# Interleaving eight channels in the line buffers of a two-axis Toeplitz stage

**Profiler page.** The page is one execution under the profiler, slowest core; times in us unless marked ns, Lnnn a source line. Parts: engine busy times, 40 slices in busy tenths (PEclk is TensorE's granted clock), DMA queues, the critical chain, the costliest instruction groups (busy, mean ns, idle before and its releaser), DMA issues.

```text
span 204.9 us, 5174 instructions
## 1 busy us (share of the span) xinstructions
PE 178.6 (87%) x2173; PEld 148.7 (73%) x2173; DVE 150.3 (73%) x307; ACT 120.6 (59%) x221; POOL 76.1 (37%) x86
## 2 busy tenths in 40 slices
PE   7688899999994978998979999978399988679994
PEld 6345368799994878997944779633399977578993
DVE  2678999599999998246587525999934999853344
ACT  2499969782706999248347446499478710165531
POOL 1578485073918930000135413540000739221100
PEclk9999999999999799999999999999979999975999
DMA  5999910000000000000000000000000000000022
GB/s 143 283 317 400 331 33 3 5 3 3 3 3 0 5 0 0 3 0 0 3 2 0 0 3 0 0 2 0 3 0 3 3 3 0 2 0 0 3 76 77
DMA packets 5451, 8.80 MB, mean 43 GB/s; under 512 B 2412, under 2 KB 4652, under 8 KB 5300
## 3 DMA queue, kind: packets, MB, share of 16 engines
q1 hardware_dynamic: 5428, 8.47, 13.2%
HBM read 7.68 MB, written 0.79 MB: 41 GB/s over the span
## 4 chain that ended last, share of the span: by engine, by line
PE 38%; DVE 37%; ACT 10%; issue 6%; POOL 4%; DMA 3%; SPq 1%; DVEq 0%; ACTq 0%
DVE gtu_arena L1109 7%; PE ps L785 6%; DVE gtu_arena L1096 6%; PE ps L816 4%; PE ps L737 4%; PE ps L826 4%; ACT gtu_arena L532 4%; PE ps L702 4%; DVE gtu_arena L1075 4%; POOL rstd L364 3%; PE ps L796 3%; DMA xs<-in_lw 3%; PE ps L805 3%; PE ps L773 3%; DVE gtu_arena L1116 2%
## 5 line engine op out<-in xcount | busy, mean ns | idle before, releaser
L364 POOL TENSOR_TENSOR rstd<-var,half_neg 128x4 f32<-128x4 f32 x20 | 20.4, 1018 | 57.6 <-DVE var L1012 30.9
L737 PEld LDWEIGHTS ps<-gtu_arena,bd 32*32 32x32 f32 x768 | 29.4, 109 | 6.1 <-issue 6.1
L737 PE MATMUL ps<-gtu_arena,bd 32*32 32x128 f32 x768 | 30.4, 277 | 3.6 <-DVE gtu_arena L1075 3.2
L758 PE MATMUL ps<-wo_sb,gtu_arena 96*128 96x96 f32 x224 | 27.4, 281 | 2.0 <-POOL gtu_arena L391 1.0
L758 PEld LDWEIGHTS ps<-wo_sb,gtu_arena 96*128 96x128 f32 x224 | 26.2, 195 | 2.9 <-issue 1.3
L702 PE MATMUL ps<-xnT,wuv_sb 96*128 96x512 f32 x48 | 23.1, 604 | 0.6 <-ACT gate L502 0.5
L502 ACT ACTIVATE gate<-ps,const_sb 32x512 f32<-32x512 f32 (+1 forms) x32 | 21.8, 682 | 2.7 <-PE ps L702 2.0
L516 ACT ACTIVATE gtu_arena<-ps 96x512 f32<-96x512 f32 x32 | 18.1, 600 | 8.2 <-PE ps L737 7.9
L386 POOL TENSOR_TENSOR gtu_arena<-gtu_arena,gate 96x1024 f32<-96x1024 f32 x4 | 9.4, 2361 | 31.9 <-DVE gtu_arena L1096 25.0
L1096 DVE STREAM_TRANSPOSE gtu_arena<-gtu_arena 96x1024 f32<-96x1024 f32 x8 | 15.0, 1930 | 7.9 <-ACT gtu_arena L516 7.9
L479 ACT ACTIVATE sq<-xt 128x384 f32<-128x384 f32 x12 | 6.2, 518 | 23.4 <-DVE xt L1139 17.9
(11 more groups left out here) (101 smaller groups left out, 327.1 us busy)
## 6 DMA issues: line engine op xcount, KB each, us to landing
spec_arena<-in_w SPq DMA_DIRECT2D x1, 3456.0 KB, 17.4
xt<-in_x SPq DMA_DIRECT2D x4, 192.0 KB, 5.5
out<-xs SPq DMA_DIRECT2D x3, 192.0 KB, 1.9
rows_sb<-in_rows SPq DMA_DIRECT2D x1, 528.0 KB, 8.6
xs<-in_lw SPq DMA_DIRECT2D x1, 512.0 KB, 5.8
ow_sb<-in_ow SPq DMA_DIRECT2D x1, 384.0 KB, 7.0
mrows_sb<-in_mrows SPq DMA_DIRECT2D x1, 320.0 KB, 3.0
wuv_sb<-in_wuv SPq DMA_DIRECT2D x1, 288.0 KB, 6.5
```

What stands on the lines that cost most here:

```text
L364: nc.gpsimd.tensor_tensor(rstd[:, ph, tiles(r)], var[:, ph, tiles(r)], half_neg[:, :], ALU.pow).then_inc(rstd_ready, 1)
L737: mm = nc.tensor.matmul(ps[quadrant(g), toep_bank(l, axis, k), P * (s % 4):P * (s % 4 + 1)], bd[quadrant(g), l, axis, s, :], src[quadrant( ...
L758: mm = nc.tensor.matmul(ps[:, r, t * E:(t + 1) * E], src[:, c, (GT * r + t) * P:(GT * r + t + 1) * P], wo_sb[:, l, c, :], start=((axis == ...
```

**Old kernel.**

- three runs: 207.67, 209.01, 213.77 us (median 209.01)
- the profiled execution: 206.73 us, span of its records 204.9 us
- TensorE (matmul) busy: 178.6 us, 87%
- VectorE busy: 150.3 us, 73%
- ScalarE busy: 120.6 us, 59%
- GpSimd busy: 76.1 us, 37%
- mean granted TensorE clock: 0.967

**Task.**

```
xn = srms(x)
u = silu(xn @ Wu + bu)                      # 192 channels
v = silu(xn @ Wv + bv)                      # 192 channels
out = tno_apply(v, a_h, axis=H) + tno_apply(v, a_w, axis=W)
return (u * out) @ Wo + bo + x
```

**Patch.** The free axis of both line buffers is laid out as 4 groups of `IL = 8` channels: inside a group the eight channels of one line lie side by side, and the lines follow one another. The transposes write and read runs of eight elements; the matmul's moving operand and ScalarE's copy back go from line to line in steps of eight elements. Sizes, order and waits stay.

```diff
+IL = 8
-        xw = region[1].rearrange("p (s n) -> p s n", s=SB)
-        xh = region[2].rearrange("p (s n) -> p s n", s=SB)
+        xw = region[1].rearrange("p (h n q) -> p h n q", h=SB // IL, q=IL)
+        xh = region[2].rearrange("p (h n q) -> p h n q", h=SB // IL, q=IL)
...
 (ScalarE, lines)
-                    nc.scalar.activation(dst[:, 4 * (k % 8):4 * (k % 8) + 4, :], ps[0:E, toep_bank(l, k // 8, k % 8), :].rearrange("p (s n) -> p s n", s=4),
+                    h, q = divmod(4 * (k % 8), IL)
+                    nc.scalar.activation(dst[:, h, :, q:q + 4].rearrange("p n q -> p q n"),
+                                         ps[0:E, toep_bank(l, k // 8, k % 8), :].rearrange("p (s n) -> p s n", s=4),
...
 (TensorE, toeplitz)
-                                                  bd[quadrant(g), l, axis, s, :], src[quadrant(g), s, :], start=True, stop=True)
+                                                  bd[quadrant(g), l, axis, s, :], src[quadrant(g), s // IL, :, s % IL], start=True, stop=True)
...
 (VectorE, to_lines_w, to_lines_h, from_w, from_h)
-                nc.vector.transpose(xw[:, :, n0:n0 + GB * N].rearrange("p s n -> p n s"),
+                nc.vector.transpose(xw[:, :, n0:n0 + GB * N, :].rearrange("p h n q -> p n h q"),
-                    nc.vector.transpose(xh[:, :, b * N:(b + 1) * N].rearrange("p s n -> p n s"),
+                    nc.vector.transpose(xh[:, :, b * N:(b + 1) * N, :].rearrange("p h n q -> p n h q"),
-                                    xw[:, :, n0:n0 + GB * N].rearrange("p s n -> p n s")).then_inc(cw_ready, 1)
+                                    xw[:, :, n0:n0 + GB * N, :].rearrange("p h n q -> p n h q")).then_inc(cw_ready, 1)
-                                        xh[:, :, b * N:(b + 1) * N].rearrange("p s n -> p n s")).then_inc(ch_ready, 1)
+                                        xh[:, :, b * N:(b + 1) * N, :].rearrange("p h n q -> p n h q")).then_inc(ch_ready, 1)
```

**Outcome.** Change in run time: +19.4%.

The kernel takes 246.81 us in the median of four runs (245.84 to 248.67), the kernel before 208.35 us in the same series: a ratio of 1.194, with a 95% interval of 1.187 to 1.201. Executions that fell into a slower state of the chip are left out of this and the later ratios, which are therefore not the quotients of the medians. The change costs 38 us.

What follows compares the result with a forecast made beforehand. The prediction took TensorE's line-by-line Toeplitz products to set the pace: 2 x 10.6 = +21 us, less 5 us of transposes, gives +16, shaded to +13. It forecast 222 us, range 204 to 234, with slower at 0.62.

Steps and rivals of the forecast that it cites:

- the first mechanism: Toeplitz stages: TensorE hops on its moving operand, 10.6 us more per layer, hiding ScalarE's longer writes and shorter width transposes back.
- VectorE's gain per transpose: Line-buffer transposes: runs of eight give back about 0.65 us on each of 16 width transposes, 0.1 us per height one.
- ScalarE's cost: Copies of finished banks: writes hopping 32 bytes per element take about 1.1 us per bank instead of 0.60, hidden behind TensorE.
- TensorE's cost per column: Toeplitz products: 0.97 ns plus VectorE's 0.65 ns gives 1.62 ns per column, 26.5 us for a layer's pair of stages.
- The step that failed: Sum over the kernel: +21 us from two layers' Toeplitz stages, -5 us from transposes; no term for later TensorE work.
- What comes off: Transposes: layer two's four width ones into lines 2.6 us, its height ones 0.7, sixteen height transposes back 1.6; -5 in all.
- The shading: Final sum: +16 us lowered to +13, as the hop may cost TensorE less.

**Why the prediction was wrong.**

The forecast was 222 us with 234 at most; the kernel took 246.81 us against 208.35. The direction and the first mechanism held; the time lay outside the range.

The main cause is TensorE's step of 32 bytes from column to column of its moving operand. A PSUM bank of four channels, 24 records in three row groups at a time, takes 1.86 us instead of 0.87, and the four Toeplitz stages grew by 29 us. The rest of the loss, 14 us, lies in the stages around them, mostly at the half clock that they leave behind. Three runs isolate the step. With TensorE and ScalarE addressing the buffers as before and VectorE's runs of eight kept, the kernel took 202.16 us. With ScalarE's step taken away and TensorE's kept it took 247.97 us in one run. With TensorE and ScalarE stepping 8 bytes instead of 32 it took 201.53 us.

- VectorE's gain per transpose: right. I gave a width transpose 0.65 us back; it went from 1.93 to 1.21 us. The Trainium skill, page Vector Engine (DVE) Microarchitecture Reference, section "5.2 Measured stream behaviour on trn2", says that runs of two adjacent words that start on an 8-byte boundary keep the full rate whatever the hop between them; the trace agrees, with 1.21 us at runs of two and of eight.
- ScalarE's cost: right. Forecast was about 1.1 us per bank, hidden behind TensorE; it measured 1.09 us, and without it the time stayed (247.97 us in one run against 246.81).
- TensorE's cost per column: right in kind, too small. I added the 0.65 ns that VectorE pays per hop to 0.97 ns per column, and had 26.5 us for the two stages of a layer; they took 29.8. A bank is 8 records of 128 columns one after another in each row group, so 1.86 us are 1.81 ns per column, and 0.87 us were 0.85 ns: the hop costs 0.96 ns. My 0.97 ns came from the second layer of the kernel before, whose 15.84 us hold 3.4 us at half clock; I took them all for full clock. The 0.65 ns taken over from VectorE was too small for TensorE. So the stages added 14 to 15 us per layer instead of 10.6, 29 in all instead of 21.
- The step that failed: the sum ended at the Toeplitz stages and took the rest of TensorE's work to go on at full clock. With the columns arriving at half the pace, the granted clock fell from 1.0 to 0.5 (2.4 to 1.2 GHz) 5.6 us into the stages of the first layer and 2.5 us into those of the second. It stayed there through the gates and projections, for about 30 and 24 us past the last stepped product. The projections, untouched by the diff, went from 281 to 412 ns per record, and the stages around the Toeplitz products lost 14 us net. I had put this term at nothing. With only the width stepping, the clock was back 4.4 us into the first layer's contiguous height stage, and the stretch of projections and matrices behind it took 14.45 us, as before, instead of 26.08: that is 11.6 of the 14 us.
- What comes off: I counted 5 us. The stretch that holds the transposes into the second layer's buffers gained 3.5, about the 3.3 that I gave it; the transposes back lay beside TensorE's work and gave nothing.
- The shading: I took 3 us off the sum because the hop might cost TensorE less than VectorE. It cost more.

So 21 - 5 - 3 = +13 us was forecast where 29 + 14 - 3.5, about +40 us of span, came.

**What to carry to other kernels.**

A layout that one engine wants is paid for by every engine that reads it; price the slowest, and give a stage that TensorE limits the contiguous or pair-wise side. VectorE needed runs of two only, and with two channels interleaved the kernel took 201.53 us, 0.974 of the time before, while four took 242.88 us in one run. Where a change slows TensorE's operand, look at what runs behind the stage too: the granted clock that a slow stage leaves is paid for by matmuls that nobody touched.

**What the hardware showed that was not expected.**

- Records stand back to back in the stepped stage (TensorE busy for the whole of each 2 us stretch, 30 records running in it), and the granted clock falls all the same. A full busy row is no sign that the clock will hold.
- How fast the clock comes back differs by what runs. With only the width stepping, the contiguous Toeplitz stage that began at half clock had it back after 4.4 us in the first layer and about 6 us in the second; the projections of the change ran 80 records in 17.38 us at half clock, and the clock rose only in the work behind them. The runs do not tell why.
- ScalarE's write step alone, with TensorE contiguous, gave 210 to 218 us, with a mean granted clock between 0.951 and 0.889 from one execution to the next. In the profiled one the clock fell near the start of the second layer's projections, after a Toeplitz stage at TensorE's full pace and a wait of 1.53 us for ScalarE; what makes it fall in one run earlier than in another stays open.
- The pace of the stepped stage, 30 records running in 2 us, is the same at 2.4 and 1.2 GHz, while a contiguous bank took 0.87 us at full and 1.70 us at half clock. So the array's clock is not what limits the stepped stage; that it is the arrival of the columns is argued from the step being the only difference, and not measured apart.
